# Two output queues, a wait behind every scan, six one-hot lanes on VectorE, and a shorter ranking in a graph network kernel

**Trace summary.** The page is one execution under the profiler, slowest core; times in us unless marked ns, Lnnn a source line. Parts: engine busy times, 40 slices in busy tenths (PEclk is TensorE's granted clock), DMA queues, the critical chain, the costliest instruction groups (busy, mean ns, idle before and its releaser), DMA issues.

```text
span 1301.3 us, 21831 instructions
## 1 busy us (share of the span) xinstructions
PE 1054.1 (81%) x4641; PEld 703.4 (54%) x4641; DVE 782.9 (60%) x2600; ACT 801.3 (62%) x1935; POOL 768.7 (59%) x816
## 2 busy tenths in 40 slices
PE   3988989468888888677666776999999999999326
PEld 1465555246667666444333443756666675668325
DVE  6799987678877777787787775901020303104457
ACT  5499999726776666599988894733332424333134
POOL 3260000647777777777777775177777777778440
PEclk9898888758877787788999888999999999999568
DMA  4020000325655555333333335412111211212942
GB/s 141 33 75 1 0 0 0 124 58 177 201 174 177 177 181 171 105 105 105 105 105 105 105 104 77 142 27 75 42 42 42 58 42 41 57 42 52 357 159 91
DMA packets 73336, 126.15 MB, mean 97 GB/s; under 512 B 20700, under 2 KB 51234, under 8 KB 73298
## 3 DMA queue, kind: packets, MB, share of 16 engines
q0 software_dynamic: 31728, 64.95, 19.3%
q1 hardware_dynamic: 38428, 57.60, 12.9%
q10 hardware_dynamic: 3142, 3.20, 0.7%
HBM read 102.19 MB, written 23.49 MB: 97 GB/s over the span
## 4 chain that ended last, share of the span: by engine, by line
POOL 26%; PE 22%; DMA 19%; issue 14%; DVE 9%; ACT 8%; ACTq 1%; DVEq 1%; SPq 0%; POOLq 0%
POOL big_g L607 21%; DMA big_m<-h_rows,region 17%; PE bank L1104 9%; POOL big_m L593 3%; PE bank L1045 2%; PE bank L1137 2%; ACT big_m L742 2%; PE bank L1067 2%; PE bank L938 2%; ACT big_g L769 1%; DVE big_g L1497 1%; DVE xs L1446 1%; ACT big_m L754 1%; POOL big_m L619 1%; PE bank L1111 1%
## 5 line engine op out<-in xcount | busy, mean ns | idle before, releaser
L593 POOL DMA_INDIRECT big_m<-h_rows,region x440 | 421.3, 957 | 291.7 <-issue 204.0
L1104 PE MATMUL bank<-big_m 128*128 128x256 f32 x880 | 324.5, 489 | 132.4 <-DMA big_m<-h_rows,region 97.8
L607 POOL DMA_INDIRECT big_g<-gat_rows,src_sorted x281 | 280.3, 997 | 120.7 <-issue 85.3
L1104 PEld LDWEIGHTS bank<-big_m 128*128 128x128 f32 x880 | 181.2, 236 | 250.0 <-DVE xs L1446 107.3
L1446 DVE TENSOR_TENSOR xs<-xs,bank 128x256 f32 x440 | 182.8, 415 | 122.9 <-PE bank L1104 97.0
L1180 PE MATMUL bank<-big_w,big_h 128*128 128x256 f32 x800 | 186.8, 381 | 0.6 <-ACT big_y L841 0.6
L1171 PE MATMUL bank<-big_t,big_w 128*128 (+1 forms) x448 | 175.8, 548 | 1.3 <-DVEq L1609 0.8
L1180 PEld LDWEIGHTS bank<-big_w,big_h 128*128 128x128 f32 x800 | 146.5, 191 | 35.0 <-issue 9.6
L1171 PEld LDWEIGHTS bank<-big_t,big_w 128*128 128x128 f32 x448 | 79.3, 191 | 87.2 <-issue 82.7
L832 ACT ACTIVATE big_h<-bank,b_sb 128x512 f32<-128x512 f32 (+1 forms) x112 | 69.8, 632 | 89.5 <-PE bank L1171 88.3
L841 ACT ACTIVATE big_y<-bank 128x256 f32<-128x256 f32 x100 | 38.1, 383 | 138.0 <-PE bank L1182 138.0
(11 more groups left out here) (383 smaller groups left out, 1532.6 us busy)
## 6 DMA issues: line engine op xcount, KB each, us to landing
big_t<-gat_key_rows SPq DMA_DIRECT2D x24, 768.0 KB, 4.5
expert_rows<-big_y SPq DMA_DIRECT2D x24, 512.0 KB, 2.9
big_m<-h_rows,region POOLq DMA_INDIRECT x440, 2.8
big_g<-gat_rows,src_sorted POOLq DMA_INDIRECT x281, 2.4
big_w<-in_L_ffn_W SPq DMA_DIRECT2D x8, 512.0 KB, 7.4
big_g<-expert_rows SPq DMA_DIRECT2D x7, 512.0 KB, 14.2
h_rows<-big_y SPq DMA_DIRECT2D x25, 128.0 KB, 1.7
xs<-in_x ACTq DMA_DIRECT2D x1, 3072.0 KB
```

The costliest lines, as they stand in the source:

```text
L593: pool.indirect_dma_start(rows[:, k % slots, :], None, table, bass.IndirectOffsetOnAxis(ap=numbers[:, k:k + 1], axis=0)).then_inc(landed[k ...
L607: pool.indirect_dma_start(GT[:, k, :], None, gat_dram, bass.IndirectOffsetOnAxis(ap=src_sorted[:, k:k + 1], axis=0)).then_inc(gat_in[sum(k ...
L1104: nc.tensor.matmul(agg_bank(u), S1[:, u, :], msgs[:, u, :], start=True, stop=True).then_inc(S["slots_free"], 1)
```

**Timings so far.**

| what | value |
|---|---|
| median of three runs | 1308.36 us |
| the profiled execution, its span | 1303.06 us, 1301.3 us |
| busy PE, DVE, ACT, POOL | 1054.1, 782.9, 801.3, 768.7 us |
| sorting stage, 100 to 200 us: busy PE, DVE, ACT | 89.01, 91.15, 94.41 us |
| last tail, 1270 to 1302 us: busy PE, DVE, ACT | 19.11, 23.15, 12.74 us |
| L607, 281 gathers: shortest, median, longest | 940, 944, 5020 ns |
| the same, mean and idle before | 997 ns; 120.7 us, of it 85.3 us issue |
| ranking of the first part, first L1754 to L1758 | 1252.56 to 1255.55 us |
| last addition of VectorE (L1784), start and merged length | 1291.02 us, 2.46 us |

**Reference program.**

```python
x = x + gnn(layernorm(x))        # x: 3125 x 256; 53125 edges
x = x + ffn(layernorm(x)[None])  # shown at B = 1; M = 3125 tokens, EX = 4 experts, 4 heads

def gnn(x):
    msgs = (x @ W)[src_rows] * edge_weight[:, None]
    return segment_sum(msgs, destination, 3125) + bias

def ffn(x):                       # edge_index: 32768 edges and one loop per node
    h = (x @ W_gat).reshape(M, HEADS, EX)
    e = leaky_relu(a_src[src] + a_dst[dst])
    alpha = softmax of e over the edges of one dst
    agg = segment_sum(h[src] * alpha[:, :, None], dst) + b_gat
    scores = layernorm(agg).mean over heads       # M x 4
    w, experts = softmax of the two best scores
    out = sum over experts e of g[e] * (gelu(x @ W1[e] + b1[e]) @ W2[e] + b2[e])
```

**Change tried.**

`LANES_DVE` is 6; `lo2_h` is a 16-bit copy of the low keys, and `ol1_pairs` the lanes in pairs. Six of the 18 one-hot lanes of a sorting turn are made by one comparison on VectorE. Six row loads that were issued once the last gathers had landed are issued behind the store of the sums. Each of the twenty scans of the first five blocks is followed by a wait for it. The ranking compares three groups of experts instead of six pairs. ScalarE's exponential, square root and second exponential for the second part stand elsewhere in its order, and TensorE runs 18 matmuls ahead of the first combined tile. VectorE's 12 tiles are stored by GpSimd, TensorE's 13 by SyncE.

```diff
             sp.wait_ge(gat_in[len(ENDS) - 1], 16 * (ENDS[-1] - ENDS[-2]))
-            for t in range(Y_EARLY, Y_EARLY + 6):
-                load_y(t)
             sp.wait_ge(S["sums_sent"], 16 * len(ENDS))
             sp.wait_ge(S["cols_T"], 1)
-            for t in range(Y_EARLY + 6, Y_EARLY + 14 + Y_GT):
+            for t in range(Y_EARLY, Y_EARLY + 14 + Y_GT):
                 load_y(t)
             sp.wait_ge(S["carried"], 1)
             for t in range(Y_EARLY + 14 + Y_GT, NT):
                 load_y(t)
 
-            for t in range(NT):
-                if t in PE_TILES:
-                    sp.wait_ge(S["out_by_act"], PE_TILES.index(t) + 1)
-                else:
-                    sp.wait_ge(S["out_by_dve"], DVE_TILES.index(t) + 1)
-                rows = P if t < NT - 1 else N_LAST
-                sp.dma_start(out[t * P:t * P + rows, :], xs[0:rows, t, :]).then_inc(S["out_sent"], 16)
-            sp.wait_ge(S["out_sent"], 16 * NT)
+            for n, t in enumerate(PE_TILES):
+                sp.wait_ge(S["out_by_act"], n + 1)
+                sp.dma_start(out[t * P:(t + 1) * P, :], xs[:, t, :]).then_inc(S["out_sent"], 16)
+            sp.wait_ge(S["out_sent"], 16 * len(PE_TILES))
 
...
                                         bass.IndirectOffsetOnAxis(ap=endpos[:, t:t + 1], axis=0)).then_inc(sums_in[int(t in NODE_PARTS[1])], 16)
+            for n, t in enumerate(DVE_TILES):
+                pool.wait_ge(S["out_by_dve"], n + 1)
+                rows = P if t < NT - 1 else N_LAST
+                pool.dma_start(out[t * P:t * P + rows, :], xs[0:rows, t, :]).then_inc(S["rows_sent"], 16)
+            pool.wait_ge(S["rows_sent"], 16 * len(DVE_TILES))
 
...
 
-                for u in range(CG):
+                for u in range(CG - LANES_DVE):
                     last = nc.scalar.activation(ol1[:, side, u, :], iota16[:, 0:P], ACT.Square, scale=-1.0, bias=lo2[:, ds(g * CG + u, 1)])
...
             gate_diagonals(0)
+            joined_exp(1)
             gate_diagonals(1)
-            joined_exp(1)
             for n in range(2, len(PE_TILES) + 1):
+                if n == len(NODE_PARTS[0]):
+                    act.wait_ge(S["gate_ready"], 2)
                 if n < len(PE_TILES):
                     gate_diagonals(n)
+                if n == 2:
+                    score_root(1)
                 combined_leaves(n - 2)
-                if n == 3:
-                    score_root(1)
-                if n == 5:
+                if n == 4:
                     gate_exp(1)
...
                 for u in range(CG):
-                    last = nc.tensor.matmul(bank[0][:, u * NT:(u + 1) * NT], ol1[:, side, u, :],
+                    by_dve = u - (CG - LANES_DVE)
+                    lanes = ol1[:, side, u, :] if by_dve < 0 else ol1_pairs[:, side, by_dve // 2, :, by_dve % 2]
+                    last = nc.tensor.matmul(bank[0][:, u * NT:(u + 1) * NT], lanes,
                                             OH[:, ds(g * CG + u, 1), :].rearrange("p a t -> p (a t)"), start=True, stop=True)
...
 
+            pe.wait_ge(S["var_c"], 1)
+            for n in range(18):
+                last = nc.tensor.matmul(bank[7][:, 0:512], ident_h[:, :], iota16[:, :], start=True, stop=True)
+            last.then_inc(S["warm_mm"], 1)
+            pe.wait_ge(S["warm_mm"], 2)
             for n, t in enumerate(PE_TILES):
...
                 last.then_inc(S["hots_ready"], 1)
+                if g >= 2:
+                    dve.wait_ge(S["cnt_mm"], g)
+                V.tensor_tensor(ol1_pairs[:, side, :, :, :], iota2[:, :, :].unsqueeze(1).to_broadcast([P, LANES_DVE // 2, P, 2]),
+                                lo2_h[:, (g + 1) * CG - LANES_DVE:(g + 1) * CG].rearrange("p (h e) -> p h e", e=2).unsqueeze(2).to_broadcast([P, LANES_DVE // 2, P, 2]),
+                                ALU.is_equal)
                 V.tensor_tensor(OH[:, g * CG:(g + 1) * CG, :], iota16[:, 0:NT].unsqueeze(1).to_broadcast([P, CG, NT]),
...
                                                     GT[:, c0 - 1, j:j + 1] if k else 0.0, ALU.mult, ALU.add))
+                    if k < len(ENDS) - 1:
+                        steps.wait()
                 steps.wait()
...
                 steps.done(V.tensor_reduce(score.rearrange("p e t -> p t e"), row_of.rearrange("p t (h e) -> p t e h", e=EX), AX, ALU.add))
-                steps.mark(V.memset(rank, 0.0))
+                for a in range(EX):
+                    steps.mark(V.memset(rank[:, a, :], float(EX - 1 - a)))
                 steps.done(V.tensor_scalar(score, score, 1.0 / HEADS, None, ALU.mult))
-                for a in range(EX):
-                    for b in range(a + 1, EX):
-                        steps.done(V.tensor_tensor(small[:, 0, :], score[:, a, :], score[:, b, :], ALU.is_ge))
-                        steps.mark(V.tensor_tensor(rank[:, b, :], rank[:, b, :], small[:, 0, :], ALU.add))
-                        steps.mark(V.scalar_tensor_tensor(rank[:, a, :], rank[:, a, :], 1.0, small[:, 0, :], ALU.add, ALU.subtract))
-                        steps.wait()
+                wins = square.rearrange("p t c -> p (t c)")[:, 0:EX * (EX - 1) // 2 * w].rearrange("p (n t) -> p n t", t=w)
+                wins = {d: wins[:, n:n + EX - d, :] for d, n in ((1, 0), (2, EX - 1), (3, 2 * EX - 3))}
+                for d in wins:
+                    steps.mark(V.tensor_tensor(wins[d], score[:, 0:EX - d, :], score[:, d:EX, :], ALU.is_ge))
+                steps.wait()
+                for d in wins:
+                    steps.done(V.tensor_tensor(rank[:, d:EX, :], rank[:, d:EX, :], wins[d], ALU.add))
+                    steps.done(V.tensor_tensor(rank[:, 0:EX - d, :], rank[:, 0:EX - d, :], wins[d], ALU.subtract))
                 steps.mark(V.tensor_scalar(rank, rank, 2.0, None, ALU.is_lt))
```

More of the change, by code:

```diff
@@ L115, in gnn_moe_kernel @@
     NODE_PARTS = (range(0, 13), range(13, NT))
-    PE_TILES = [t for t in NODE_PARTS[0]]
+    PE_TILES = [t for t in range(len(NODE_PARTS[0]) + 0)]
     DVE_TILES = [t for t in range(NT) if t not in PE_TILES]
@@ L119, in gnn_moe_kernel @@
     T5 = 5
+    LANES_DVE = 6
     TWICE = 64
@@ L253, in gnn_moe_kernel @@
         hi2, n_ = part(region, n_, [C2T])
+        lo2_h, n_ = part(region, n_, [C2T], F16)
         assert n_ <= n_tiled
@@ L331, in gnn_moe_kernel @@
         cnt_i, _ = part(big_m, 6 * NT * NG, [NT, NG], I32)
-        ol1, _ = part(big_m, 0, [2, CG, P], BF16)
+        ol1, n_ = part(big_m, 0, [2, CG - LANES_DVE, P], BF16)
+        ol1_pairs, _ = part(big_m, n_, [2, LANES_DVE * P], BF16)
+        ol1_pairs = ol1_pairs.rearrange("p s (h l e) -> p s h l e", l=P, e=2)
         by_g = [part(big_g, i * NT * NG, [NG, NT])[0] for i in range(3)]
@@ L418, in gnn_moe_kernel @@
             sums_ready sums_sent var_c std_c wexp_in wexp_out
-            gate_ready diag_ready combined_mm out_by_act out_by_dve out_sent b2_ready""".split()
+            gate_ready diag_ready combined_mm out_by_act out_by_dve out_sent rows_sent b2_ready""".split()
         S = {n: sem(n) for n in names}
@@ L1368, in _ @@
             steps.done(V.tensor_scalar(keyc2[:, 0:C2], hi2[:, 0:C2], float(P), MIDDLE, ALU.mult, ALU.subtract))
+            steps.mark(V.tensor_copy(lo2_h, lo2))
             steps.done(V.tensor_tensor(keyc2[:, 0:C2], keyc2[:, 0:C2], lo2[:, 0:C2], ALU.add))
```

**Predicted.** Bounds: ScalarE in the sorting stage, GpSimd's attention gathers, and the scores and end. Terms 4 + 3.5 + 4.5 + 2.5 + 2.5 + 3 = 20 us gave 1288 us, range 1281 to 1298.

**Effect.** The kernel now needs 1.8% less time.

The changed kernel takes 1285.38 us, the median of four runs (1283.66 to 1285.9), against 1308.62 us (1306.1 to 1309.58); the ratio is 0.9823, with a 95% interval of 0.9806 to 0.984. The profiled execution took 1283.66 us, and its span fell from 1301.3 to 1281.9 us, 19.4 us. The runs of before spread more than those of after (1295.7 to 1306.5 us on the chip of the first experiments), so the share of each part is read inside the spans, from one event to the next, and not from the medians. The changed kernel was not measured again on the two chips of the experiments, where the kernel before took 1303.69 and 1305.86 us in the median; a difference of about 1 us between the median of an experiment and 1285.38 us therefore shows nothing.

What follows compares the result with a forecast made beforehand.

Steps and rivals of the forecast that it cites:

- the sort of the edges: Sorting stage: moving six squares and a third of the Relu off ScalarE makes sixteen turns 4 us shorter.
- the second store queue: Output stores at the end: a second queue saves 3 us of the 8 us that stores in order needed.
- the three other terms: Attention gathers 3.5 us, store of the sums 4.5 us, scores 2.5 us for ranking plus 2.5 us for exponential and root.
- The term for the turns: Sorting turns: ScalarE's 8.9 us falls by 2.5 us, VectorE becomes the limit near 8.6 us; sixteen turns give 4 us.
- the 8.9 us: Sorting stage: length of one turn on ScalarE, taken from 12 wide Relus in 107 us.
- The waits behind the scans: Attention: gaps on VectorE give back most of about 15 us lost by GpSimd's 281 gathers; only 3.5 us counts.
- The step on ScalarE's table load: Last attention block: its exponential can't run before ScalarE's table load at 1204.97, so scans end near 1211, not 1214.4.
- The store of the sums: Last block's store: 7.54 us beside early row loads, about 3 with them held back, a gain of 4.5 us.
- The scores: Ranking loses about 1.2 of 3.0 us a part, 2.5 us; earlier exponential and unwaited root load give 2.5 us.
- The forecast's 8 us: End of the kernel: the stores in order were said to end 8 us after the last addition.
- The failed step: Output stores: a queue of 33.74 us was said to hold VectorE's tiles behind TensorE's last.
- Gapless additions of VectorE: Part of the strongest way to slower, 1313 us: they block GpSimd's stores as scans blocked gathers; slower overall 0.03.

**Why the prediction was right, and which of its terms missed.**

The forecast was 1288 us and the kernel takes 1285.38 against 1308.62: it is 23 us faster, and 19.4 us in the profiled spans. The terms of the forecast summed to 20 us. That this is so near is partly luck: the sort of the edges gave 5.9 us more than forecast, the second store queue 3.7 less, and the three other terms together 2.7 less.

**The main cause is the sort of the edges.** The forecast was that with six of eighteen one-hot lanes moved to VectorE, ScalarE stops being the limit of a turn and sixteen turns give 4 us. The cause is shown: with all lanes back on ScalarE the kernel took 1293.86 us, its span was 10.0 us longer, and the sort took 159.3 us instead of 149.1.

The term for the turns came out near. Behind its first, VectorE's turns were 8.93 us apart and are now 8.66, forecast as 8.9 and 8.6 (by which sixteen turns are 4.8 us and not 4), and the time from VectorE's first to its last one-hots fell from 146.7 to 142.2 us, 4.5. Two steps to it were less exact. The comparison of 768 elements took 0.55 us, not 0.43. And the 8.9 us was got by counting twelve Relus in a window of 107 us, while from first to last they were 9.10 us apart: that it fits VectorE's turn is chance. Nor was ScalarE alone the limit before. From 100 to 200 us it was busy 94.4 us and waited 5.6 us for TensorE, which waited 10.7 us for a copy that ScalarE makes behind the Relu.

What the forecast left out is the end of the sort, 5.8 of the 10.3 us. Before the change ScalarE and TensorE needed another 12.7 us behind VectorE's last one-hots, now 6.9 us (216.43 to 223.33). With the squares moved and the Relu left wide, VectorE's turns were those of the changed kernel, the end took 10.0 us and the sort 152.2 us. So the fewer squares are 7.2 us of the gain, 4.5 in the turns and 2.7 at the end. The narrower Relu is about 2 of the other 3.1 us: TensorE's granted clock near the end was 1.00 in the changed kernel's trace and 0.84 with the wide Relu, and three kernels with an unchanged sort and 0.84 there needed 7.9 to 8.1 us for the end.

**The waits behind the scans** were to give back most of 15 us of the gathers, of which 3.5 us would count. The mean gather did fall from 997 to 959 ns, 10.8 us over 281, and the stretch from the sorted indices to the last block's exponential is 3.0 us shorter. The step on ScalarE's table load held: the exponential starts as that load ends (1195.76 and 1.28 us). The load itself came 0.6 us later behind the sort than before, since the earlier gathers let 3.2 MB of sums be stored (263 columns of 96 bytes on 128 partitions) beside the last expert rows, and ScalarE waited 4.28 us for those rows' store. That the two stores slow each other is an inference: the last rows landed in 3.1 us, and in 2.0 us without the waits.

How much of the 3.0 us is the waits' own depends on what they are compared with. The stretch took 976.7 us before and takes 973.7; without any wait it took 974.6 (1286.08 us in all, mean gather 986 ns), and with each scan waiting for the one before, which leaves no gap, 978.7 (1289.55 us in all, 999 ns). So the waits are worth between 0.9 and 5.0 us there, by how the gathers fall against the scans. The last of these kernels has as many waits as the changed one, which shows that it is the gap that lets a gather on. The Trainium skill, "SBUF — State Buffer", section "Who interferes with whom", says that VectorE and GpSimd share one pair of ports as an exclusive lock, held for a whole instruction, and that VectorE's operations with two inputs in SBUF contend with a GpSimd operation that reads SBUF. The traces agree that one blocks the other. They differ on the length: single scans are 0.25 to 0.41 us, but a gather took 5.02 us and ended 0.8 us behind the last of the scans that followed each other.

**The store of the sums** was forecast to be 4.5 us shorter without row loads beside it; 3.0 us came. With six loads put back early it took 7.33 us instead of 4.78 from issue to the first gather, but at VectorE's last addition only 1.6 us of that were left, and 0.4 us in the median, which is less than the medians can tell apart.

**The scores**, from the first node gather to VectorE's last addition, were forecast 5 us shorter; 4.3 us came. Ranking went from 2.99 to 1.75 us a part (forecast 1.2 us less), the wait for the exponential from 2.10 to 0.42 us, that for the root from 2.18 to 0.34. A new wait took 1.74 us back: part two now stands ready before its node gathers have landed. These are rows of the two traces; no run undid the scores alone, nor the 18 matmuls that TensorE runs ahead of its first tile. Behind them that tile's eight matmuls took 1.97 us instead of 3.43, the granted clock being 1.00 (2.4 GHz) there instead of 0.50 (1.2 GHz).

**The second store queue** was forecast to save 3 us; from VectorE's last addition to the end it is 7.75 us, and was 7.04. The forecast's 8 us were counted from an addition that two more followed. The failed step read the 33.74 us of SyncE's queue as a backlog. A merged row spans its waits: the queue had caught up within 3 us of VectorE's end. The comparison that counts is that of both ends: before, the end stood 10.3 us behind ScalarE's last tile, and TensorE's tiles were done 3.2 us ahead of VectorE's. The other parts of the change brought them within 1.1 us of each other, and there one queue costs 1.5 us: with all stores back on SyncE the end came 9.3 us behind the last addition (1287.39 us in all). Gapless additions of VectorE did not hold GpSimd's stores: they were issued in 0.54 to 0.58 us each.

What stays open: the medians differ by 23.2 us and the spans by 19.4. The profiled run of before, 1303.06 us, lay under its median, and no run says which stretch varies.

**What to carry to other kernels.**

Take the length of a pipelined turn from the starts of one operation, not from a count in a window, and do it for each engine that shares in the turn. Add what the slower ones still have to finish behind the last turn: here that end was over half of the gain of the sort. When one engine's work is made to finish early, ask what its next transfer will meet, as the sums met the last expert rows. A merged row of a queue shows when it was used, not that it was full.

**What the runs showed of the hardware that was not expected.**

A GpSimd gather of 0.94 us can be held until VectorE's scans, following each other without a gap, have ended: it took 3.60 us beside a run of 4.97 us, 5.02 us beside one of 6.36 us, and ended 0.8 us behind the last scan each time. Not every one is held: the gather before the one of 5.02 us began 0.8 us into the same scans and took 1.08 us, and another, 2.4 us into a run of 5.04 us, took 1.74 us. With a gap behind each of twenty 75-wide scans the gathers beside them took 0.94 to 1.03 us, and the scans 8.77 instead of 6.36 us. Additions of three operands (`scalar_tensor_tensor`) that follow each other every 0.40 us did not hold GpSimd's plain stores of 0.54 us; whether they would hold a gather wasn't tried.
